# Expert outputs scatter-added into the output tensor, and the index copies and a recurrence moved, in a one-core vision-tower kernel

## The edit

The base products and their addition to `hb` move to the time of the first two blocks, their result is stored into `out`, and the scatters add into `out` itself; `sums`, its reading back and the additions at the end are gone. Scaled rows have two places, used in turn; each scatter still waits until the one before it has landed. VectorE copies the index columns; the gather stands four blocks ahead of the scatter in GpSimd's order instead of three. The number of blocks is rounded up to an even one, since VectorE's and GpSimd's loops take two blocks a pass. The recurrence of reciprocals is replaced by a linear one (two operations a step on up to 20 columns), done with its finish before the second block.

```diff
-    sums = nc.dram_tensor("sums", (TOKENS, D), F32, kind="Internal").ap()
-        ysb = g_sb
+        ysb = (g_sb, bw_sb)
...
@@ SyncE
-            for f in range(2):
-                sp.dma_start(sums[f * HT:(f + 1) * HT].rearrange("(t p) d -> p t d", p=P),
-                             hb[:, half[f], :]).then_inc(S["d_base"], 16)
...
-            sp.wait_ge(S["p_done"], 1)
-            for q in range(4):
-                sp.dma_start(yb[:, 2 * q:2 * q + 2, :], sums[...]).then_inc(S[f"d_yb{q}"], 16)
-            for q in range(4):
-                sp.wait_ge(S["v_out"], q + 1)
-                sp.dma_start(out[...], hb[:, 2 * q:2 * q + 2, :]).then_inc(S["d_out"], 16)
+            for f in range(2):
+                sp.wait_ge(S["v_out"], 2 * f + 2)
+                sp.dma_start(out[f * HT:(f + 1) * HT].rearrange("(t p) d -> p t d", p=P),
+                             hb[:, half[f], :]).then_inc(S["d_base"], 16)
@@ GpSimd
-            def gather(b):
-                pool.tensor_copy(cur[:, 0:1], gid[:, bass.ds(b, 1)]).then_inc(S["p_gidx"], 1)
-                pool.wait_ge(S["p_gidx"], b - 1)
+            def gather(b, index, copied):
+                pool.wait_ge(S["pe_xT"], b)
                 pool.sem_inc(S["p_pass"], 1)
-                gather_rows(xg, cur[:, 0:1], S["d_gather"])
+                if copied is not None:
+                    pool.wait_ge(S["v_gidx"], copied)
+                    pool.sem_inc(S["p_pass"], 1)
+                gather_rows(xg, index, S["d_gather"])
-            def scatter(b):
+            def scatter(b, index, rows, earlier):
                 pool.wait_ge(S["v_y"], b + 1)
                 pool.sem_inc(S["p_pass"], 1)
-                pool.tensor_copy(cur[:, 1:2], sid[:, bass.ds(b, 1)]).then_inc(S["p_sidx"], 1)
-                pool.wait_ge(S["p_sidx"], b + 1)
-                pool.sem_inc(S["p_pass"], 1)
-                pool.indirect_dma_start(sums, bass.IndirectOffsetOnAxis(cur[:, 1:2], 0), ysb[:, :], None,
+                if earlier is not None:
+                    pool.wait_ge(S["d_scatter"], earlier)
+                    pool.sem_inc(S["p_pass"], 1)
+                pool.indirect_dma_start(out, bass.IndirectOffsetOnAxis(index, 0), rows[:, :], None,
                                         bounds_check=last_row, oob_is_err=False, compute_op=ALU.add
                                         ).then_inc(S["d_scatter"], 16)
...
+            for b in range(2, 5):
+                gather(b, gid[:, b:b + 1], None)
             pool.wait_ge(S["d_base"], 32)
-            pool.wait_ge(S["pe_xT"], 2)
-            gather(2)
-            with pool.Fori(0, m) as i:
-                pool.wait_ge(S["pe_xT"], i + 3)
-                pool.sem_inc(S["p_pass"], 1)
-                gather(i + 3)
-                scatter(i)
-            scatter(m)
-            scatter(m + 1)
+            scatter(0, sid[:, 0:1], ysb[0], None)
+            gather(5, gid[:, 5:6], None)
+            scatter(1, sid[:, 1:2], ysb[1], 16)
+            with pool.Fori(0, inner) as i:
+                gather(i * 2 + 6, cur[:, 0:1], i * 2 + 1)
+                scatter(i * 2 + 2, cur[:, 2:3], ysb[0], i * 32 + 32)
+                gather(i * 2 + 7, cur[:, 1:2], i * 2 + 2)
+                scatter(i * 2 + 3, cur[:, 3:4], ysb[1], i * 32 + 48)
+            gather(inner * 2 + 6, cur[:, 0:1], inner * 2 + 1)
+            for k in range(4):
+                scatter(inner * 2 + 2 + k, cur[:, 2 + k % 2:3 + k % 2], ysb[k % 2], inner * 32 + 32 + 16 * k)
@@ VectorE
-            def fraction(start, stop):
-                for n in range(start, stop):
-                    link(dve.tensor_tensor_reduce(chj[:, n, :], ch[:, n - 1, :], ...))
-                    link(dve.reciprocal(chd[:, 1, n:n + 1], chd[:, 0, n:n + 1]))
-                    link(dve.scalar_tensor_tensor(ch[:, n, :], ch[:, n - 1, :], chd[:, 1, n:n + 1], ...))
+            def grow_chain(start, stop):
+                for n in range(start, stop):
+                    w = n + 1
+                    link(dve.tensor_tensor(step[:, w:], grow[:, n, w:], grow[:, n + 1, w:], ALU.add))
+                    link(dve.scalar_tensor_tensor(grow[:, n + 2, w:], grow[:, n + 1, w - 1:WIDE - 1],
+                                                  slope[:, n:n + 1], step[:, w:], ALU.mult, ALU.add))
+            def features():                 # twelve small operations, six of them linked
+                ...
-            def take_y(b):
+            def take_y(b, parity, earlier):
+                if earlier is not None:
+                    dve.wait_ge(S["d_scatter"], earlier)
+                    dve.tensor_copy(cur[:, 2 + parity:3 + parity], sid[:, bass.ds(b, 1)])
                 dve.wait_ge(S["pe_y"], b + 1)
-                dve.tensor_scalar(ysb[:, :], b4[:, 0:D], wslot[:, 1, bass.ds(b, 1)], None,
+                dve.tensor_scalar(ysb[parity][:, :], b4[:, 0:D], wslot[:, 1, bass.ds(b, 1)], None,
                                   ALU.mult).then_inc(S["v_y"], 1)
-            fraction(1, 5)
+            def next_rows(b, parity):
+                dve.tensor_copy(cur[:, parity:parity + 1], gid[:, bass.ds(b, 1)]).then_inc(S["v_gidx"], 1)
+            def add_base(q):
+                dve.wait_ge(S["pe_base"], q + 1)
+                dve.tensor_tensor(hb[:, 2 * q:2 * q + 2, :], (b5, b6)[q % 2]..., hb[...], ALU.add
+                                  ).then_inc(S["v_out"], 1)
+            grow_chain(0, 4)
             low_x(0)
-            fraction(5, 11)
+            grow_chain(4, PLACES)
+            features()
+            middle = dve.value_load(nblk[0:1, 3:4], ...)
             low_x(1)
...
-            fraction(11, 12)
             take_h(0)
             low_x(2)
-            fraction(12, 14)
-            take_y(0)
+            add_base(0)
+            add_base(1)
+            take_y(0, 0, None)
+            add_base(2)
+            add_base(3)
             take_h(1)
             low_x(3)
-            fraction(14, PLACES)
...
+            take_y(1, 1, None)
+            with dve.Fori(0, middle) as i:
+                take_h(i * 2 + 2)
+                low_x(i * 2 + 4)
+                next_rows(i * 2 + 6, 0)
+                take_y(i * 2 + 2, 0, i * 32 + 16)
+                take_h(i * 2 + 3)
+                low_x(i * 2 + 5)
+                next_rows(i * 2 + 7, 1)
+                take_y(i * 2 + 3, 1, i * 32 + 32)
...
@@ TensorE
-            with pe.Fori(1, n) as i:
+            # block 1 by itself, as in the loop, with the base products around its down(e_down)
+            turn_x(xg)
+            pe.wait_ge(S["a_combT"], 2)
+            pe.wait_ge(S["v_sw"], 1)
+            pe.wait_ge(S["d_feat"], 32)
+            base(0)
+            base(1)
+            pe.wait_ge(S["v_hgT"], 2)
+            pe.wait_ge(S["v_wslot"], 1)
+            down(e_down)
+            pe.wait_ge(S["v_out"], 1)
+            base(2)
+            pe.wait_ge(S["v_out"], 2)
+            base(3)
+            with pe.Fori(2, n) as i:
```

More of the change, by code:

```diff
@@ L48 @@
 BLOCKS = (TOP * TOKENS - E) // P + E
-BCOLS = BLOCKS + 1
+EVEN = BLOCKS + BLOCKS % 2
+BCOLS = EVEN + 2
 FAR = 2 * TOP * TOKENS
@@ L217, in tower @@
         sid = sb("sid", [P, BCOLS], I32)
-        cur = sb("cur", [P, 2], I32)
-        emt = sb("emt", [1, BCOLS, E])
+        cur = sb("cur", [P, 4], I32)
+        emt = sb("emt", [1, BCOLS, E - 1])
         emtf = sb("emtf", [1, BCOLS])
         emap = sb("emap", [1, BCOLS], I32)
-        nblk = sb("nblk", [1, 2], I32)
+        nblk = sb("nblk", [1, 4], I32)
         comb = sb("comb", [P, TILES, E])
@@ L227, in tower @@
         v2 = sb("v2", [P, PLACES])
[L228 to L233, removed]
-        z = sb("z", [IMAGES, 2, PLACES])
-        zz = sb("zz", [IMAGES, 4, PLACES])
+        slope = sb("slope", [P, PLACES])
+        z = sb("z", [IMAGES, 2, PLACES])
+        WIDE = PLACES + 4
+        scratch = qk[:, 3]
+        grow = scratch[:, 0:(PLACES + 2) * WIDE].rearrange("p (n w) -> p n w", w=WIDE)
+        step = scratch[:, 400:400 + WIDE]
+        back = scratch[0:IMAGES, 432:464].rearrange("p (c n) -> p c n", c=2)
+        prod = scratch[0:IMAGES, 464:560].rearrange("p (a c n) -> p a c n", a=3, c=2)
+        det = scratch[0:IMAGES, 560:568]
         xg_first = sb("xg_first", [P, D])
@@ L243, in tower @@
         xbh = sb("xbh", [P, P], F32R)
-        ysb = g_sb
-        yb = attn[:, 0:TILES * D].rearrange("p (t d) -> p t d", t=TILES)
+        ysb = (g_sb, bw_sb)
         gate_ps = (b2k, b3)
@@ L263, in tower @@
             p_ones a_sig v_sig v_comb pe_combT v_feat d_feat v_sw a_combT d_gather pe_xT a_xh pe_up0 pe_up1
-            a_ge pe_hgT v_hgT pe_y v_y d_scatter pe_base d_yb0 d_yb1 d_yb2 d_yb3 v_out d_out p_gidx p_sidx
+            a_ge pe_hgT v_hgT pe_y v_y d_scatter pe_base v_out v_gidx
             p_pass v_sq p_done p_hi p_lo p_b1 v_xl d_first t_col p_clear v_lo a_q1 p_q1 a_g1 p_g1 a_t v_t v_cw
@@ L341, in _ @@
                              z[:, r, :]).then_inc(S["d_feat"], 16)
-            sp.wait_ge(S["p_done"], 1)
```

(141 more changed lines are left out.)

## What the kernel has to compute

```python
# x: layer-normed h, (64 images, 16 tokens, D=192); E = 8 experts, F = 768, K = 2
def bk_green_diag(a):                       # a complex, 16 places an image
    def step(c, ai):
        d = ai - 1.0 / c
        return (d, d)
    ...                                     # d from the left, e from the right
    G = 1.0 / (d + e - aT)
    return jnp.swapaxes(G, 0, 1)
v = jnp.clip(x @ v_w + v_b, -3.0, 3.0)
G = bk_green_diag((-2.0 + v).astype(jnp.complex64) - 1j)
feats = jnp.stack([G.real, G.imag], axis=-1)
topv, topi = jax.lax.top_k(jax.nn.softmax(x @ gate_w + gate_b), K)
topv = topv / jnp.sum(topv, axis=-1, keepdims=True)
comb = jnp.sum(topv[..., None] * jax.nn.one_hot(topi, E), axis=2)
y = jnp.einsum('bnef,efd->bned', jax.nn.gelu(jnp.einsum('bnd,edf->bnef', x, w1) + b1), w2) + b2
out = h + jnp.einsum('bne,bned->bnd', comb, y) + bk_scale * (jnp.clip(feats, -10, 10) @ out_w + out_b)
```

## Baseline

| what | value |
|---|---|
| time, median of 3 runs | 264.7 us (264.34 to 265.59) |
| the profiled execution's own time | 264.72 us |
| its span in the trace | 262.9 us |
| PE busy | 193.5 us, 74% |
| DVE busy | 157.6 us, 60% |
| POOL busy | 112.8 us, 43% |
| chain of waits: DMA `sums<-g_sb,cur` | 24% of the span |
| TensorE's granted clock, 160 to 240 us | 1.00 of full speed |
| expert loop, first to last scatter start | 148.3 to 250.5 us |

### Profiler output for the unedited kernel

How to read it: one execution, slowest core, us unless ns; L and a number is a source line. 1 busy time by engine, 2 the same in 40 slices (tenths; PEclk the granted TensorE clock), 3 DMA queues, 4 the chain that set the end, 5 groups by cost and what they waited for, 6 DMA issues and landing times.

```text
span 262.9 us, 4135 instructions
## 1 busy us (share of the span) xinstructions
PE 193.5 (74%) x1067; PEld 166.5 (63%) x1068; DVE 157.6 (60%) x462; ACT 81.7 (31%) x185; POOL 112.8 (43%) x136
## 2 busy tenths in 40 slices
PE   3987787279997454661269998889999898898800
PEld 2986674148876343561138987779879787787700
DVE  4599997696766998637877664333433334333203
ACT  3133161526646135231053323233224222232000
POOL 5000053464754772541352454565556554554220
PEclk9999997557998978555557999999999999999955
DMA  6999005102443935388900112222201312223026
GB/s 169 402 409 291 2 0 139 40 0 64 123 133 102 171 107 151 95 266 247 308 17 17 25 30 39 34 30 32 42 20 30 44 30 45 30 30 42 4 55 190
DMA packets 21251, 26.34 MB, mean 100 GB/s; under 512 B 3529, under 2 KB 16807, under 8 KB 21240
## 3 DMA queue, kind: packets, MB, share of 16 engines
q1 hardware_dynamic: 17128, 22.52, 28.6%
q0 software_dynamic: 4112, 3.69, 9.5%
HBM read 22.21 MB, written 4.33 MB: 101 GB/s over the span
## 4 chain that ended last, share of the span: by engine, by line
DVE 32%; DMA 31%; PE 17%; issue 11%; ACT 3%; POOL 2%; SPq 1%; POOLq 1%; DVEq 1%
DMA sums<-g_sb,cur 24%; DVE early L715 4%; DVE g_sb L1039 3%; DVE early L723 3%; DVE early L708 3%; DMA attn<-in_mult_w_dram 2%; DMA xg<-hn_rows,cur 2%; DVE hn L801 2%; POOL cur L462 1%; DMA attn<-sums 1%; DMA shared<-in_w_dram 1%; DVE attn L886 1%; DVE shared L964 1%; DVE early L770 1%; PE psT L1117 1%
## 5 line engine op out<-in xcount | busy, mean ns | idle before, releaser
L1322 PE MATMUL psE<-attn,qk 128*128 x240 | 43.2, 330 | 1.3 <-DVE qk L1034 1.3
L1322 PEld LDWEIGHTS psE<-attn,qk 128*128 128x128 f32 x240 | 38.5, 190 | 2.4 <-issue 1.5
L466 POOL DMA_INDIRECT sums<-g_sb,cur x20 | 32.0, 1601 | 16.6 <-POOL cur L462 16.6
L661 ACT ACTIVATE qk<-psT 128x384 f32<-128x384 f32 x40 | 19.2, 480 | 48.2 <-PE psT L1315 47.1
L1039 DVE TENSOR_SCALAR g_sb<-psE,wslot 128x192 f32<-128x192 f32 x20 | 8.4, 418 | 36.5 <-DMA sums<-g_sb,cur 36.2
L448 POOL DMA_INDIRECT xg<-hn_rows,cur x19 | 19.1, 1007 | 15.2 <-POOL cur L454 15.2
L1117 PE MATMUL psT<-early,X 128*128 128x193 f32 (+1 forms) x128 | 25.0, 354 | 0.4 <-DMA X<-in_pixels_dram 0.4
L1117 PEld LDWEIGHTS psT<-early,X 128*128 128x128 f32 (+1 forms) x128 | 23.7, 210 | 0.9 <-DMA X<-in_pixels_dram 0.9
L1034 DVE COPY qk<-psT 128x384 f32<-128x384 f32 x40 | 20.4, 553 | 1.9 <-PE psT L1315 1.8
L1027 DVE TENSOR_TENSOR xal<-bank,xah 128x128 fp32r<-128x128 f32 x21 | 6.1, 292 | 23.8 <-ACT xbb L655 23.8
L1303 PE MATMUL psT<-w1ah,xah 128*128 x40 | 17.7, 443 | 1.0 <-ACT xbh L658 1.0
(11 more groups left out here) (332 smaller groups left out, 434.0 us busy)
## 6 DMA issues: line engine op xcount, KB each, us to landing
shared<-in_w_dram SPq DMA_DIRECT2D x32, 192.0 KB, 3.3
attn<-in_w_dram SPq DMA_DIRECT2D x8, 576.0 KB, 6.8
X<-in_pixels_dram SPq DMA_DIRECT2D x6, 512.0 KB, 10.3
attn<-in_mult_w_dram SPq DMA_DIRECT2D x6, 480.0 KB, 9.8
X<-in_pixels_dram SPq DMA_DIRECT2D x2, 384.0 KB, 4.4
hn_rows<-hn SPq DMA_DIRECT2D x2, 384.0 KB, 2.7
sums<-hb SPq DMA_DIRECT2D x2, 384.0 KB, 4.1
attn<-sums SPq DMA_DIRECT2D x4, 192.0 KB, 3.0
```

The costliest lines, as they stand in the source:

```text
L466: pool.indirect_dma_start(sums, bass.IndirectOffsetOnAxis(cur[:, 1:2], 0), ysb[:, :], None, bounds_check=last_row, oob_is_err=False, compu ...
L661: act.activation(hg[:, part * FH:(part + 1) * FH], (b0, b1)[part][:, 0:FH], ACT.Gelu_apprx_tanh).then_inc(S["a_ge"], 1)
L1322: mm = pe.matmul(b4[:, 0:D], hT[:, c, :], w2s[:, bass.ds(e * FC + c, 1), :], start=(c == 0), stop=(c == FC - 1))
```

## On the chip

The kernel now needs 3.1% less time.

| what | before | after |
|---|---|---|
| median, 20 runs each | 264.64 us (263.14 to 266.48) | 262.55 us (255.28 to 265.59) |
| ratio to before | | 0.969 (95% interval 0.9656 to 0.9723) |
| the profiled execution's own time | 264.72 us | 256.97 us |
| its span in the trace | 262.9 us | 254.7 us |
| PE busy | 193.5 us, 74% | 192.3 us, 76% |

The kernel became faster by 3.1%, 264.6 to 256.4 us by the ratio.

The account below looks back on a forecast made before the run. It took the VectorE, GpSimd and scatter ring to bound the loop, TensorE's 4.74 us afterwards. Gains of 11 and 9 us less costs of 3.5, 2.9, 2 and 3 gave 256.1; a block count gave 252.5, so 254, range 249.5 to 258.5.

Parts of the forecast that it names:

- The loop: Expert loop: scaling and copying leave the ring, TensorE's 4.74 us sets the pace, 0.6 us less a block, 11 us over about 18.
- the ring: Expert loop before the change: VectorE's scaling, GpSimd's index copy and the scatter wait on one another, about 5.35 us a block.
- The gap: Between successive scatters in the loop: 0.8 us stays on top of 3.55 us on average, 4.35 us a scatter.
- The tail: End of the kernel, 253.9 to 262.9: reload, additions and store of the output go, 9 us less.
- The last scatters: End of the loop: four scatters trail the last gather one by one at 4.35 us, ending about 3 us later.
- The recurrence ahead of the second block: Before the second block's low parts: the whole recurrence stands there, 4.5 us later, 1 us regained before it.
- The base products: First blocks: eight products enter TensorE's path at 0.36 us each, 2.9 us, plus 2 us if at the lower clock.
- The plain sum: Whole kernel: 264.7 less 11 and 9, plus 3.5, 2.9, 2 and 3, gives 256.1 us.
- a second count, block by block: Whole kernel counted forward block by block: 252.5 us, after which the forecast took 254.
- The way to slower: Loop: a gather queues behind the scatter in flight, 6.1 us a block, 278 us; chance of slower 0.04.

## Looking back

### Why the prediction was right, and where its terms were off

The forecast was 254 us (249.5 to 258.5), faster; measured were 256.4 us by the ratio 0.969. The main cause of the gain is the second place for scaled rows. Before, the scaling waited for the scatter of the same place to land, 5.4 us a block, while TensorE needed 4.77. Two runs that differ only in the number of places, both with the scatter three blocks behind the gather, show it: with one place the span was 264.3 us and the loop 5.23 us a block, with two 254.3 us and 4.87, and with one place the chain of waits ran scatter, landing, index copy, scaling, scatter.

- The loop. Forecast: 18 blocks at 0.6 us, 11 us. Measured 11.45 from the second to the last scaling. Each step in the sum below is the length of these 18 blocks in one kernel less that in the next: taking the index copies to VectorE with one place 2.8 us (96.91 to 94.13; the kernel with one place also has the rest of the change, so the step is not pure), the second place 6.5 (to 87.61), the fourth block between gather and scatter 2.15 (to 85.46). With two places the copies matter little: put back on GpSimd they cost 1.8 us. The forecast had the scaling and the copies leave the ring together; once there were two places, only the scaling's leaving was worth much.
- The gap. The forecast kept 0.8 us between a landing and the next scatter after the index copies had left GpSimd, and rightly: it stands there with and without a copy.
- The tail. Forecast: all 9 us from the last landed scatter to the end go. This is the term that was mis-sized: from the last scatter's start to the end of the span it was 12.4 us before and 7.2 after, so 5.2 of 9 us were won. What stayed is GpSimd's closing drain. It takes 3.58 us in both kernels and starts when the last scatter has landed. Before, it ran beside the reload and the store of the output; after, nothing is left to hide it. With SyncE waiting for the last scatter in GpSimd's place the drain ran beside the transfer, and last scatter to end took 5.5 us, not 7.2.
- The last scatters. Forecast: they trail by 3 us. From the last scaling to the last scatter's start it was 1.6 us before and 3.7 after: 2.1. With one block less between gather and scatter it was 1.5, but the 18 blocks took 2.15 us longer, most of it at an early gather held behind a scatter. A shorter distance only at the end was not tried.
- The recurrence ahead of the second block. Forecast: 4.5 us late, 1 regained, so 3.5. From the first to the third input transpose it was 9.80 us before and 14.77 after, 5.0 more: 3.9 in which TensorE stood still, and 1.0 for its clock after the pause. With the recurrence left out it was 9.91 us. Whether pieces of the new recurrence between the blocks, as the old one stood, would cost less was not tried.
- The base products. Forecast: 2.9 us, and 2 if they run at the lower clock. They took 3.1 us (1.56 each for two groups of four, from 148.24 and from 151.88) and began as the clock rose, so the 2 us did not fall on them. With products and additions moved back to the end, the stretch from the first input transpose to the second scaling was 3.35 us shorter. Against that stood 4.3 us at the end. So the part of the change that scatter-adds into the output was worth about 1 us in the traces and up to 4 by the ratios, where the forecast's terms leave 4.1 (9 less 2.9 and 2).
- In front altogether: forecast 8.4 us (3.5, 2.9, 2), measured 7.34 from the first input transpose to the second scaling. The 1.00 us by which that transpose came earlier is not shown to be the change's.

The plain sum gave 256.1, within 0.3 us of the measured 256.4, and that closeness is partly luck: the tail was put 3.8 us too high as a gain (9 for 5.2), and the costs were too high by 1.1 in front (8.4 for 7.3) and 0.9 at the last scatters (3 for 2.1), with the earlier start and the loop making up most of the rest. The forecast then leaned toward a second count, block by block, that gave 252.5. Its working is not on record. The time of an execution exceeds the span by about 2 us here, so 252.5 ends near 250.5, where the last scatter landed (250.8): it fits a count that left out the closing drain.

The way to slower, a gather that queues behind the scatter in flight at 6.1 us a block, did not come: gathers landed 2.7 us after their start (median; 2.6 to 3.7), though in the loop a scatter started 1.3 us behind each, and TensorE's weight loads waited 1.1 us for their rows in all. From the transpose to the gather it is 1.2 us, so a median gather has its rows there after 3.9 us, with 0.9 to spare against TensorE's 4.77; the slowest makes 4.9 and has none.

### What to carry to other kernels

Follow the ring of one buffer link by link, and subtract the pace of the next engine: what the second buffer gives is the difference, 0.6 us of 5.4 here, not the length of the links taken out. Work moved from the end to the start is paid where it lands: 4.3 us won at the end, 3.35 paid in front. And a last transfer is not the end of the program: work taken away there can uncover an engine's closing, 3.58 us here. Let another engine that is already idle wait for the transfer, so that the closing runs beside it.

### What the runs showed of the hardware

- GpSimd's instruction for an indirect scatter is over after 1.55 to 1.64 us, and in the chains of waits shown what waits for it is released 3.2 to 3.6 us after its start. The Trainium skill, in "Perfetto Trace Analysis", section "DMA Instruction — SWDGE (GPSIMD)", says that the profiler ends such an instruction when the last descriptor is written and not when the data has moved; the trace of the changed kernel agrees, 1.57 against 3.54 us for the scatter at 239.16.
- Where an indirect transfer had to wait, it started about 0.8 us after the release: 0.75 at the scatter of 243.48, 0.80 and 0.83 behind an index copy on GpSimd, and 0.96 from the end of the transpose's record to the gather of 224.05.
- GpSimd's closing drain took 3.58 us in the kernel before (from 254.0) and in the changed one (from 250.9). Started before the last scatter it was recorded for 5.44 us, to 3.7 us behind the end of that instruction.
- TensorE's granted clock was back at the lower level (1.2 GHz) for its first products after it had stood still from 140.1 to 143.99 us (0.64 and 0.68 on the mean from 140 to 150), and without that pause it stayed at the upper one (2.4 GHz; 0.95 and 1.00).
